# A two-layer graph network on one core: second-table clears held until a pair's sums land, and products of 32 and 64 rows padded to 128

## The edit

The clear of the second table for pair j now waits until the scatter of pair j has landed (the last eight excepted), and stands eight places behind the loads in the sync engine's program instead of four. The products of 32 and 64 rows become products of 128 rows: their operands lie in buffers whose further rows are set to zero once at the start, and the packed weights have zeros in the rows taken in addition. The layer-1 edge scalars get buffers of their own (`attr1T`) for that.

```diff
--- before.py
+++ after.py
@@ -125,10 +125,10 @@
         def packed(name, rows=P):
             return weights[0:rows, PLACE[name]]
 
-        fc1 = [packed("fc1_0"), packed("fc1_1", 32)]
+        fc1 = [packed("fc1_0"), packed("fc1_1")]
         fc2 = [packed(f"fc2_{l}") for l in range(2)]
         lin1_m = [packed(f"lin1_m{l}") for l in range(2)]
-        lin1_z = [packed(f"lin1_z{l}", 2 * V) for l in range(2)]
+        lin1_z = [packed(f"lin1_z{l}") for l in range(2)]
         mapA = [packed(f"mapA{l}") for l in range(2)]
         mapB = [packed(f"mapB{l}") for l in range(2)]
         mapC = packed("mapC", 3 * V)
@@ -155,6 +155,7 @@
         attrT = four("attrT", [P, P])
         dst_row = four("dst_row", [P, PAIR], I32)
         xgT = two("xgT", [P, 3, P])
+        attr1T = four("attr1T", [P, P])
         xz = two("xz", [P, 2, V])
         hidT = two("hidT", [P, P])
         hs = two("hs", [P, 2, D + 2 * V])
@@ -178,7 +179,7 @@
         zT = four("zT", [T * V, P])
         x1g = eight("x1g", [P, T, D])
         x1z = two("x1z", [P, T, V])
-        z1T = four("z1T", [2 * V, 2, P])
+        z1T = four("z1T", [P, 2, P])
         tab2 = [sb(f"tab{h}", [P, 2, T * 192]) for h in range(RING // 2)]
         tab = [tab2[u // 2][:, u % 2, :].rearrange("p (t c) -> p t c", t=T) for u in range(RING)]
         gate = two("gate", [P, T, 96])
@@ -330,7 +331,7 @@
 
                     wait_count(sp, s_hid, j - 3)
                     R2 = 2 * LAYERS[l]["R"]
-                    sp.dma_start(attrT[u][0:R2, :], A[f"attrT{l}"][bass.ds(m, 1)].rearrange("a k e -> k (a e)")).then_inc(s_attr[u], 16)
+                    sp.dma_start((attr1T if l else attrT)[u][0:R2, :], A[f"attrT{l}"][bass.ds(m, 1)].rearrange("a k e -> k (a e)")).then_inc(s_attr[u], 16)
 
                 def load_dst_row(j, m, u):
 
@@ -348,6 +349,9 @@
                                          zeros[:, 0:n // P * W0]).then_inc(s_zero[0], 16)
 
                 def clear_table1(j, m, u):
+
+                    if not (isinstance(m, int) and m >= NP - 8):
+                        sp.wait_ge(s_scat[u % 4], landed(j, u % 4, 4, 32))
                     sp.dma_start(table[1][bass.ds(m * GROUP, GROUP), :].rearrange("(p t) c -> p (t c)", t=T),
                                  zeros[:, 0:T * LAYERS[1]["ROW"]]).then_inc(s_zero[1], 16)
 
@@ -371,7 +375,7 @@
                     for u in range(4):
                         sp.wait_ge(s_store[u], stored(NG, u))
                 run_stages(sp, base, NP, 10, [(0, load_attr), (0, load_dst_row)] +
-                           ([(0, clear_table0), (4, clear_table1)] if l == 0 else [(4, store_base), (0, load_x1)]), RING)
+                           ([(0, clear_table0), (8, clear_table1)] if l == 0 else [(4, store_base), (0, load_x1)]), RING)
 
                 W = LAYERS[l]["ROW"]
 
@@ -541,7 +545,7 @@
 
                     pe.wait_ge(s_attr[u], landed(j, u % 4, 4))
                     wait_count(pe, s_hidsb, j)
-                    mm(hidT_ps, fc1[l][0:R2, :], attrT[u][0:R2, :], start=True, stop=True).then_inc(s_hid, 1)
+                    mm(hidT_ps, fc1[l][:, :], (attr1T if l else attrT)[u][:, :], start=True, stop=True).then_inc(s_hid, 1)
 
                 def first_map(j, m, u):
 
@@ -550,7 +554,7 @@
                     pe.wait_ge(s_hidsb, j + 1)
                     for t in range(2):
                         mm(h_ps[:, t, 0:M], xgT[u][:, t, :], lin1_m[l][:, :], start=True, stop=True)
-                    mm(h_ps[:, :, M:D], xgT[u][0:2 * V, 2, :], lin1_z[l][:, :], start=True, stop=True).then_inc(s_h, 1)
+                    mm(h_ps[:, :, M:D], xgT[u][:, 2, :], lin1_z[l][:, :], start=True, stop=True).then_inc(s_h, 1)
 
                 def edge_weights(j, m, u):
 
@@ -622,7 +626,7 @@
                     for t in range(2):
                         q = slice((2 * b + t) * P, (2 * b + t + 1) * P)
                         mm(n1_ps[:, t, 0:M], xT[v][:, q], self_m[1][:, :], start=True, stop=True)
-                    mm(n1_ps[:, :, M:D], z1T[v][:, b, :], self_z[1][0:2 * V, 0:2 * V], start=True, stop=True).then_inc(s_n1, 1)
+                    mm(n1_ps[:, :, M:D], z1T[v][:, b, :], self_z[1][:, 0:2 * V], start=True, stop=True).then_inc(s_n1, 1)
 
                 def turn1a(g, m, u):
                     turn1(g, 0, u)
@@ -750,7 +754,7 @@
                     act.wait_ge(s_nT, 2 * (g - NG) + b + 1)
                     wait_count(act, s_n1, 2 * (g - NG - 3) + b)
                     copy(xT[v][:, 2 * b * P:2 * (b + 1) * P], x1T_ps)
-                    copy(z1T[v][:, b, :], z1T_ps).then_inc(s_nTsb, 1)
+                    copy(z1T[v][0:2 * V, b, :], z1T_ps).then_inc(s_nTsb, 1)
 
                 def copy_nTa(g, m, u):
                     copy_nT(g, 0, u)
@@ -800,7 +804,11 @@
         def _(dve):
             tt, stt = nc.vector.tensor_tensor, nc.vector.scalar_tensor_tensor
             nc.vector.memset(zeros[:, :], 0.0).then_inc(s_fill, 1)
+            for u in range(4):
+                nc.vector.memset(attr1T[u][:, :], 0.0)
+                nc.vector.memset(z1T[u][:, :, :], 0.0)
             for u in range(2):
+                nc.vector.memset(xgT[u][:, :, :], 0.0)
                 nc.vector.memset(msg[1][u][:, :, 161:162], 1.0)
             dve.wait_ge(s_w, 16)
             for w, f in scales:
```

## The program it belongs to

```python
# per edge, layer 1 (layer 0 is alike, with 64 edge scalars and a cross product more)
h = silu(edge_scalars @ (Wfc1 / sqrt(FC_IN)))        # FC_IN = 16 (64 in layer 0)
w = h @ (Wfc2 / sqrt(FC_H))                          # weights of the edge's products
f0 = x0 @ Wl1_0 * a * inv8                           # scalars, 64
f1 = einsum('num,uv->nvm', x1, Wl1_1) * a * inv32    # vectors, 32 x 3
e0, e1 = f0[edge_src], f1[edge_src]
mid0 = w0 * e0 * sh0
mid1 = w3 * einsum('eum,em->eu', e1, sh1) / sqrt(3)
mid2 = w1[:, :, None] * e0[:, :, None] * sh1[:, None, :]
mid3 = w2[:, :, None] * e1 * sh0[:, :, None]
# per node
n_k = segment_sum(mid_k, edge_dst) (layer 1: divided by the node's edge count)
conv = maps of n_k by Wl2_s, Wl2_v;   sc = maps of x by Wsc0, Wsc1
x = layernorm(x + sc + alpha * conv)
```

## Where the time went without the edit

| what | value |
|---|---|
| time, median of 3 runs | 2304.73 us (2291.07 to 2305.65) |
| profiled execution: its time, its span | 2324.6 us, 2322.9 us |
| busy over the span: TensorE, VectorE, ScalarE, GpSimd | 70%, 64%, 46%, 65% |
| chain that ended last, by engine | TensorE 34%, DMA 25%, issue 15%, GpSimd 11%, VectorE 6% |
| 150 to 750 us (edges, layer 0): scatter instructions, two per pair | 157 in 600 us |
| the same stretch: TensorE busy, granted clock, DMA share | 511.6 of 600 us, 0.85, 0.56 |
| 1400 to 2000 us (edges, layer 1): scatter instructions | 169 in 600 us |
| 1480 to 2000 us: TensorE busy, granted clock, DMA share | 518.5 of 520 us, 1.00, 0.71 |
| 2000 to 2322 us (nodes, layer 1): TensorE busy, DMA share | 7.8 of 322 us, 0.88 |

### Profiler output for the unedited kernel

How to read it: one execution, slowest core, us unless ns; L and a number is a source line. 1 busy time by engine, 2 the same in 40 slices (tenths; PEclk the granted TensorE clock), 3 DMA queues, 4 the chain that set the end, 5 groups by cost and what they waited for, 6 DMA issues and landing times.

```text
span 2322.9 us, 47312 instructions
## 1 busy us (share of the span) xinstructions
PE 1618.9 (70%) x10302; PEld 1415.7 (61%) x10302; DVE 1483.1 (64%) x5814; ACT 1073.2 (46%) x3532; POOL 1517.3 (65%) x2020
## 2 busy tenths in 40 slices
PE   3198888888888856666664799999999999500000
PEld 2187777777777746556664588888888888400000
DVE  3176666666666628888887355555556565278886
ACT  1043333333333315776666344444444444246666
POOL 3066666666667645666666377777777777478877
PEclk8598888888888878988887799999999999755555
DMA  9955555555555537888885467777777777499996
GB/s 392 385 132 113 117 119 111 121 110 121 111 121 119 129 69 234 264 257 249 251 260 194 121 156 160 159 158 160 158 158 156 157 160 160 94 332 356 351 344 249
DMA packets 267940, 439.47 MB, mean 189 GB/s; under 512 B 34992, under 2 KB 145264, under 8 KB 264688
## 3 DMA queue, kind: packets, MB, share of 16 engines
q1 hardware_dynamic: 164400, 306.89, 41.6%
q0 software_dynamic: 75264, 67.79, 21.1%
q10 hardware_dynamic: 28224, 64.24, 7.2%
HBM read 235.50 MB, written 203.27 MB: 189 GB/s over the span
## 4 chain that ended last, share of the span: by engine, by line
PE 34%; DMA 25%; issue 15%; POOL 11%; DVE 6%; SPq 4%; ACT 4%; ACTq 1%; POOLq 0%; DVEq 0%
DMA table<-sums,row_all 15%; DMA tab<-table 8%; PE ps L624 4%; PE ps L563 4%; POOL table L455 3%; PE ps L625 3%; SPq L347 3%; POOL half_rstd L491 3%; DVE res L983 2%; ACT y L784 2%; PE ps L603 2%; PE ps L552 2%; PE ps L586 2%; PE ps L572 2%; PE ps L588 2%
## 5 line engine op out<-in xcount | busy, mean ns | idle before, releaser
L455 POOL DMA_INDIRECT table<-sums,row_all x392 | 630.6, 1609 | 451.5 <-ACT sums L738 200.6
L784 ACT ACTIVATE y<-res,shift,rstd 128x160 f32<-128x160 f32 x784 | 343.3, 509 | 223.7 <-POOL rstd L494 183.8
L723 ACT COPY msg<-ps 128x192 f32<-128x192 f32 (+1 forms) x196 | 57.6, 294 | 652.7 <-PE ps L605 391.8
L926 DVE SCALAR_TENSOR_TENSOR x1g<-ps,a_all,x1g 128x160 f32<-128x160 f32 x392 | 132.5, 379 | 225.3 <-PE ps L625 151.5
L438 POOL DMA_INDIRECT xg<-x_rows,src_all x196 | 196.3, 1001 | 68.2 <-issue 59.4
L438 POOL DMA_INDIRECT xg<-in_x_rows,src_all x196 | 201.8, 1030 | 59.6 <-issue 59.6
L586 PE MATMUL ps<-weights,midT 128*128 128x128 f32 (+1 forms) x784 | 175.0, 308 | 37.4 <-DVE msg L886 35.2
L992 DVE BATCH_NORM_STATS2 stats<-res 128x6 f32<-128x160 f32 x784 | 195.7, 312 | 5.7 <-issue 0.3
L881 DVE TENSOR_TENSOR pe<-ps,ea_all 128x192 f32<-128x192 f32 x196 | 70.1, 358 | 191.3 <-ACT msg L723 124.3
L491 POOL TENSOR_TENSOR half_rstd<-var,minus_half 128x8 f32<-128x8 f32 x98 | 167.6, 1710 | 14.0
L513 POOL TENSOR_TENSOR gate<-gate,a_all 128x384 f32<-128x384 f32 x98 | 89.4, 912 | 129.0 <-ACT gate L776 116.2
(11 more groups left out here) (109 smaller groups left out, 4865.0 us busy)
## 6 DMA issues: line engine op xcount, KB each, us to landing
tab<-table SPq DMA_DIRECT2D x98, 384.0 KB, 3.9
table<-zeros SPq DMA_DIRECT2D x24, 1536.0 KB
table<-zeros SPq DMA_DIRECT2D x98, 324.0 KB
tab<-table SPq DMA_DIRECT2D x98, 324.0 KB, 5.3
x_rows<-y ACTq DMA_DIRECT2D x98, 320.0 KB, 3.0
x1g<-x_rows SPq DMA_DIRECT2D x98, 320.0 KB
base_rows<-x1g SPq DMA_DIRECT2D x98, 320.0 KB
x1g<-base_rows SPq DMA_DIRECT2D x98, 320.0 KB, 4.9
```

The source lines that it names most:

```text
L455: pool.indirect_dma_start(out=table[l], out_offset=bass.IndirectOffsetOnAxis(ap=row_all[:, at:at + 1], axis=0), in_=sums[j % 4][:, t, 0:W] ...
L784: last = nc.scalar.activation(y[u][:, t, :], res[u][:, t, :], ACT.Identity, scale=rstd[u][:, t:t + 1], bias=shift[u][:, t:t + 1])
L926: last = stt(x1g[v][:, 2 * b + t, :], n1_ps[:, t, :], a, x1g[v][:, 2 * b + t, :], ALU.mult, ALU.add)
```

## Timing with the edit

Run time went down by 3.7%.

The kernel after takes 2214.84 us (median of 4 runs, 2209.65 to 2218.22) against 2303.34 us (4 runs): a ratio of 0.9629, 95% interval 0.9596 to 0.9662. The profiled execution of after took 2213.97 us with a span of 2212.2 us.

The account below looks back on a forecast made before the run. The prediction took the scatter chain to bound layer 0 and TensorE layer 1, with the scatter chain close behind. It summed 2305 - 75 - 35 to about 2195 us, range 2130 to 2260.

Parts of the forecast that it names:

- 75 us in layer 0: Layer 0 edge stage: clears placed right after a landing save 0.85 us for some 88 pairs, 75 us.
- 35 us in layer 1: Layer 1 edge stage: the scatter chain stops the gain at about 0.35 us per pair, 35 us over 98 pairs.
- Layer 0 is set by the scatter's landing: Layer 0: the chain of waits is the scatter alone, period 7.75 us, 5.0 us of it landing; TensorE has slack.
- 0.85 us per pair: Layer 0: landing falls to about 4.1 us with clears moved, gathers and loads still there; 0.85 us less per pair.
- about 1.1 us of 7.1 us per pair in layer 1: Layer 1, TensorE busy without a gap: two such products in nodes1, one in first_map and the 32-row one cost 1.1 us.
- the 0.33 us read from the trace: TensorE in layer 1: about 0.33 us for each change of row count and back.
- close behind: Layer 1: scatter chain close behind TensorE, as 14 of about 84 pairs already waited for the landing last.
- The way to the slower side: Layer 0: late edge scalars idle TensorE, lower its clock; 1 us per pair more, about 2400 us; slower by over 1%: 0.03.

## Review

### Why the prediction was right on the whole, and wrong on layer 1

The main cause of the measured outcome is the wait that holds the second table's clears until a pair's sums have landed. That part alone brought the kernel from 2302.87 to 2211.94 us (ratio 0.9605, 0.9583 to 0.9627); the 128-row products alone left it at 2307.37 us (1.0013, 0.9986 to 1.004). The forecast was 2195 us, made of 75 us in layer 0 and 35 us in layer 1; measured were 2214.84 us, with 91 us in layer 0 (735.7 to 644.7) and nothing in layer 1. That the total came within 20 us is in part luck: layer 0 gave more than forecast and layer 1 less, and the two misses partly cancel.

- **Layer 0 is set by the scatter's landing, and clears placed behind it shorten it: right.** Before, the sync engine issued a clear of 324 KB 0.29 us after a pair's second scatter had begun, beside two loads, and the next scatter may not start before that landing. The period was 7.63 us per pair, and about 4.9 us of it were the landing. With the clears issued at the landing, it is 6.58 us. With the clears eight places behind but without the wait, the kernel took 2304.69 us (one run): it is the wait that gains, not the place in the program.
- **0.85 us per pair, by a landing of 4.1 us in place of 5.0: too small, since only the clears were thought to move.** The loads of the next pair stand behind the wait in the same queue and are held with it. With all clears taken out of the edge stage and the loads left alone the period was 6.94 us, so clears alone account for 0.69 us and a landing of about 4.25 us, near the forecast; with the wait and the old products it was 6.49 us, with landings of at most 3.8 us. GpSimd's waits then list no landing any more, and what sets the stage is mainly GpSimd's own work, two scatters and two gathers one behind another.
- **Products of fewer rows cost TensorE about 1.1 us of 7.1 us per pair in layer 1: right in kind and nearly in size.** (Four such products at the 0.33 us read from the trace would have been 1.3.) With 128-row products alone, TensorE was busy for 342 us of 400 where it had been busy for 399, over nearly as many instructions and at full clock: 14%, or 1.0 us per pair.
- **35 us of that would reach the time: this is the step that failed.** It took the scatter chain to lie 0.35 us per pair below TensorE's 7.1 us. It lay level with it: the period was 7.13 us before, with TensorE busy without a gap, and 7.16 us after, with TensorE idle for 13% of the time (medians). The stage took 697.8 us after the change and 691.5 before. What the scatters waited for changed: before, a pair's sums were ready 0.5 us before its scatter began, and after, 14.5 us before, so that only the landing of the pair before could hold it. A smaller store showed that it was the landing, drawn out by other traffic, and not TensorE's or GpSimd's own work: with the base store of that stage cut from 320 to 80 KB a pair, the kernel with 128-row products took 665.5 us for the stage, and the one with the old products 689.0 us, with TensorE busy without a gap. So the wider products are worth 23.5 us behind a shorter landing, and none at the traffic that there is. The 14 waits for a landing that the trace of before showed in 84 pairs had been read as "close behind"; such a count says only which wait came last while TensorE set the pace, not how long a turn of the scatter chain is.
- **The way to the slower side, edge scalars arriving late behind the wait: it happened, and no cost of it shows.** In the kernel with the wait alone TensorE does wait for its edge scalars in layer 0, 64 times and 78.1 us in 500, but a pair's sums were still ready 11.1 us before its scatter began, and the granted clock rose from 0.85 to 0.96 instead of falling.

Open is why layer 1 grew by some 7 us with 128-row products (698.6 us with them alone against 691.5), though it lies in the stretch from a pair's second scatter to the next pair's first one (5.23 us before, 5.31 after, means), and why layer 0 grew by as much beside the wait (644.7 against 637.2); neither was tried.

### What to carry to other kernels

Where each transfer waits for the one before to land, look in the timeline at what other queues issue between its start and its landing: bulk traffic with no deadline can be hung on that landing's semaphore, so that it runs while the next transfer is still being prepared, and loads behind it in the queue move along. Before shortening the engine that is busy without a gap, add up one turn of the next chain from its own durations: here about 1.9 us from a pair's first scatter to its second, 4.4 us of landing (the median after the change) and 0.8 us to the next pair's scatter, 7.1 us in all and as long as TensorE's 7.1 us. Counting how often that chain ended a wait, 14 of 84 times, did not show it. And where a wait names a producer, look when that producer was done: 29 waits here named a copy that had been ready two pairs earlier.

### What the runs showed of the hardware

A float32 product of 64 rows among products of 128 rows cost TensorE more than the same product padded with zeros to 128 rows. Before, the 64-row product of `nodes1` took 0.36 us for its two passes and the 128-row product behind it 0.47, where its like further on took 0.28. With zero rows added, in the kernel with the short base store at a granted clock of 1.00, the two take 0.17 and 0.33 us:

```profile
1600.57 0.17 PE ps L629 x2
1600.74 0.33 PE ps L607 x2
1601.07 0.28 PE ps L608 x2
```

That is 0.33 us a time. The Trainium skill (TensorEngine Tiling (Array Packing), section Key Properties) states that changing the tiling mode drains TensorE. The durations above fit that, with a price of 0.33 us; that a 64-row product is another tiling mode, or the drain itself, no run here shows.

The sync engine's plain transfers slowed GpSimd's indirect ones although they are issued by another engine: a landing of about 4.9 us beside them in layer 0, of about 4.25 us with the clears taken out, and of 3.61 us at the quiet end of the stage. The Trainium skill (DMA: Bandwidth & Descriptors, section Issuing engines are not separate DMA queues) says that transfers issued by several engines run on the same 16 DMA engines and interleave; the runs agree: letting them take turns took the kernel from 2302.87 to 2211.94 us.
